# The attention's products as 64x32 tiles, with even and odd heads half a slot apart

## What was changed

Every product of the attention has 64 contraction rows and 32 columns of weights, so that two products, one on each half of the rows, are issued alternately. Even units use the lower half of the rows and odd units the upper half. The maximum is taken off by a product of its own (`less_maximum`). An odd unit begins in the second half of its slot and gets its maximum taken off at the start of the next slot. The weighed sum takes 224 of the 448 queries in each slot, and the two halves of the keys add into two banks, which VectorE joins at the end of a step (`add_context`). The ring of score units has three banks where it had four. The bias table is kept twice, with the lower and upper halves of its partitions exchanged in the second copy; VectorE makes it in two operations per strip, and DMAs from GpSimd's queue carry the exchanged halves. The rows of the maxima are copied once per step (`neg_rows`) where four copies were made before. The copies that set weights for the maxima beside the keys are gone, and those of the values are fewer. Left out below are the removed product functions, which stand in the kernel above, and renamed waits, layouts of loads and copies, and temporaries that share storage.

```diff
-            for r in range(NR):
-                pool.wait_ge(strip_split, r + 1)
-                for rows in (slice(0, 32), slice(BT, BT + 32)):
-                    nc.gpsimd.tensor_copy(w["bias"][rows, r], w["max_bias"][rows, r]).then_inc(high_copied, 1)
-            pool.wait_ge(high_copied, 2 * NR)
+            for strips in GROUPS_OF_STRIPS:
+                for r in strips:
+                    pool.wait_ge(strip_split, 2 * (r + 1))
+                    for within in range(2):
+                        rows = slice(within * BT, within * BT + 32)
+                        nc.gpsimd.tensor_copy(w["bias"][rows, within, r], w["max_bias"][rows, r]).then_inc(high_copied, 1)
+                pool.wait_ge(high_copied, 2 * (strips[-1] + 1))
+                group = slice(strips[0], strips[-1] + 1)
+                for within in range(2):
+                    made, other = slice(within * BT, within * BT + BT), slice((1 - within) * BT, (2 - within) * BT)
+                    pool.dma_start(w["bias"][other, within, group], w["bias"][made, within, group]).then_inc(w["bias_crossed"], 16)

...
                 for r in strips:
                     dve.wait_ge(strip_rounded, r + 1)
-                    nc.vector.tensor_tensor(block_rows(w["bias"][:, r]), near_rows(r), block_rows(w["max_bias"][:, r]),
-                                            ALU.subtract).then_inc(strip_split, 1)
+                    for within in range(2):
+                        rows = slice(within * BT + 32, within * BT + BT)
+                        nc.vector.tensor_tensor(block_rows(w["bias"][rows, within, r]), near_rows(r)[rows], block_rows(w["max_bias"][rows, r]),
+                                                ALU.subtract).then_inc(strip_split, 1)
...
-        ks = [sb(f"ks{g}", [128, HG, TOK], F16) for g in range(NG)]
-        qs = [sb(f"qs{i}", [128, HG, CH], F16) for i in range(XB)]
+        ks = [sb(f"ks{g}", [128, HG // 2, TOK], F16) for g in range(NG)]
+        qs = [sb(f"qs{i}", [128, HG // 2, CH], F16) for i in range(XB)]
+        neg_rows = [sb(f"neg_rows{i}", [128, CH], F16) for i in range(2)]
+        pick = sb("pick", [128, HG, 32], F16)
...
-        EB, AB, CB = 0, 4, 7
-        RING, MAXIMA = 4, 3
+        EB, AB, CB = 0, 3, 6
+        RING, MAXIMA = 3, 3
...
         def weighed_at(s):

             n, i = divmod(s, NP)
+            whole, first, second = slice(0, CH), slice(0, CH // 2), slice(CH // 2, CH)
             if i in (0, 1) and n >= 1:
-                return [(n - 1, 23 + i)]
-            if 0 <= n < N and i >= 3 and i % 2:
-                return [(n, (i - 3) // 2)]
+                return [(n - 1, 23 + i, whole)]
+            if 0 <= n < N and i >= 3:
+                return [(n, (i - 3) // 2, first if i % 2 else second)]
             return []
...
+            def side_by_side(*products):
+
+                for quarter in range(4):
+                    for product, unit in products:
+                        product(unit, quarter, ps[32 * quarter:32 * quarter + 32])
+
+            def max_waits(mu):

                 mp, e = divmod(mu, 2)
                 n, i = divmod(mp, NP)
...
+
+            def maxima(mu, quarter, rows):
+
+                n, i = divmod(mu // 2, NP)
+                part, pair, first = half_of(mu), quarter % 2, i % NB * BT + quarter // 2 * 32
+                last = nc.tensor.matmul(rows[:, AB + mu % MAXIMA, 0:CH], qs[n % XB][part, pair, first:first + 32],
+                                        ks[n // NB % NG][part, pair, i // NB * CH:(i // NB + 1) * CH], start=True, stop=True)
+                if quarter == 3:
+                    last.then_inc(score_ready, 1)
+
+            def bias(unit, quarter, rows):
+
+                n, (t, j) = unit // 98, tile_and_head(unit)
+                bh, bw = key_blocks(t)[quarter // 2]
+                nc.tensor.matmul(rows[:, bank_of(unit), 0:CH], id64[half_of(j), j % 2 * 32:j % 2 * 32 + 32],
+                                 w["bias"][half_of(j), quarter % 2, n % NB - bh + NB - 1, NB - 1 - bw:2 * NB - 1 - bw, :],
+                                 start=True, stop=True)
+
+            def query_key(unit, quarter, rows):
+
+                n, (t, j) = unit // 98, tile_and_head(unit)
+                pair = j // 2 if t < 24 else quarter // 2
+                first = token0(*key_blocks(t)[quarter // 2]) + quarter % 2 * 32
+                nc.tensor.matmul(rows[:, bank_of(unit), 0:CH], ks[n // NB % NG][half_of(j), pair, first:first + 32],
+                                 qs[n % XB][half_of(j), pair, :], start=False, stop=True, skip_group_check=True)
+
+            def less_maximum(unit, quarter, rows):
+
+                n, (t, j) = unit // 98, tile_and_head(unit)
+                head = j if t < 24 else quarter // 2 * 2 + j
+                last = nc.tensor.matmul(rows[:, bank_of(unit), 0:CH], pick[half_of(j), head, :], neg_rows[n % 2][half_of(j), :],
+                                        start=False, stop=True, skip_group_check=True)
+                if quarter == 3:
+                    last.then_inc(exp_ready, 1)
+
+            def slot(s):
+
+                even, odd = 2 * s, 2 * s + 1
+                to_come = 2 * (s + AHEAD)
+                if s < 0:
+                    products = [(maxima, mu) for mu in (to_come - 1, to_come) if mu >= 0]
+                    for _, mu in products:
+                        max_waits(mu)
+                    side_by_side(*products)
+                    return
+
+                if s == 0:
+                    pe.wait_ge(w["bias_crossed"], 2 * len(range(0, NR, 3)) * 16)
+                products = []
+                if s < N * NP:
+                    emptied(pe, even)
+                    products.append((bias, even))
+                if s:
+                    products.append((less_maximum, odd - 2))
+                side_by_side(*products)
+
+                products = []
+                if s < N * NP:
+                    products.append((query_key, even))
+                if to_come - 1 < 2 * N * NP:
+                    max_waits(to_come - 1)
+                    products.append((maxima, to_come - 1))
+                side_by_side(*products)
+
+                for where in weighed_at(s):
+                    weigh(*where)
+
+                if s < N * NP:
+                    emptied(pe, odd)
+                    if s % NP == 0:
+                        pe.wait_ge(rows_copied, s // NP + 1)
+                    side_by_side((less_maximum, even), (bias, odd))
+                    products = [(query_key, odd)]
+                    if to_come < 2 * N * NP:
+                        max_waits(to_come)
+                        products.insert(0, (maxima, to_come))
+                    side_by_side(*products)
+
+            def weigh(n, t, queries):

                 g = n // NB % NG
-                if t == 0:
+                begins = t == 0 and queries.start == 0
+                if begins:
                     if n:
-                        pe.wait_ge(ctx_copied, n)
+                        pe.wait_ge(ctx_added, n)
                     else:
                         pe.wait_ge(folded_in, 17)
...
-                    v0 = (t * HEADS + head_place(g * HG + j)) * VW
-                    last = nc.tensor.matmul(ps[32 * j:32 * j + 32, CB, 0:CH], v[:, v0:v0 + 32], p[unit % PB][:],
-                                            start=t == 0, stop=t == KTILES - 1, skip_group_check=True)
-                last.then_inc(pv_done, 1)
+                    v0 = (t * HEADS + g * HG + j) * VW
+                    for half in range(2):
+                        keys = half_of(half)
+                        last = nc.tensor.matmul(ps[32 * j:32 * j + 32, CB + half, queries], v[keys, v0:v0 + 32], p[unit % PB][keys, queries],
+                                                start=begins, stop=t == KTILES - 1, skip_group_check=True)
+                if queries.stop == CH:
+                    last.then_inc(pv_done, 1)
...
-                if s < 0:
-                    maxima(s + AHEAD)
-                elif n < N:
-                    scores(s, s + AHEAD)
-                for where in weighed_at(s):
-                    weigh(*where)
+                if s <= N * NP:
+                    slot(s)
+                else:
+                    for where in weighed_at(s):
+                        weigh(*where)
...
                 elif what == SIDE_ROWS:
                     act.wait_ge(side_ready, number + 1)
-                    if m == 0:
-                        act.wait_ge(beside_set[2], 2 * XB)
-                    if m >= XB:
-                        act.wait_ge(exp_ready, (m - XB + 1) * NP * 2)
-                    for e in range(2):
-
-                        beside = slice((1 - e) * BT, (1 - e) * BT + HG)
-                        for j in range(e, HG, 2):
-                            last = nc.scalar.copy(qs[m % XB][beside, j, :], ps[beside, bank, 0:CH])
-                    last.then_inc(rows_copied, 1)
+                    if m >= 2:
```

(96 more changed lines are left out.)

## The computation

```python
q, k, v = proj(wq, bq), proj(wk, bk), proj(wv, bv)          # [B, heads, S, 16]
scores = jnp.einsum('bhqd,bhkd->bhqk', q, k) / jnp.sqrt(jnp.float32(d_k))
scores = scores + _spatial_bias_matrix(spatial_bias, H, W)[None, None]
attn = jax.nn.softmax(scores, axis=-1)
ctx = jnp.einsum('bhqk,bhkd->bhqd', attn, v)
...
out = ctx @ wo + bo
resid = out + x_seq                                         # then a layer norm with gamma and beta
```

## Baseline

| | |
|---|---|
| time, median of 3 runs | 1300.64 us (1300.21 to 1301.88) |
| the profiled execution | 1300.64 us; span of its slowest core 1298.8 us |
| TensorE busy (matmuls) | 1215.4 us, 94% of the span |
| VectorE busy | 945.7 us, 73% |
| ScalarE busy | 775.1 us, 60% |
| GpSimd busy | 120.8 us, 9% |
| chain that ended last, by engine | PE 73%, issue 6%, DVE 5%, ACT 3% |

### Its profile

The page is one execution under the profiler, slowest core; times in us unless marked ns, Lnnn a source line. Parts: engine busy times, 40 slices in busy tenths (PEclk is TensorE's granted clock), DMA queues, the critical chain, the costliest instruction groups (busy, mean ns, idle before and its releaser), DMA issues.

```text
span 1298.8 us, 49076 instructions; the slowest of 8 cores (1286.1 to 1298.8 us)
## 1 busy us (share of the span) xinstructions
PE 1215.4 (94%) x20074; PEld 410.5 (32%) x20074; DVE 945.7 (73%) x3133; ACT 775.1 (60%) x1591; POOL 120.8 (9%) x117
## 2 busy tenths in 40 slices
PE   6799777999999999999999999999999999999995
PEld 3344431322223232323232322223232332323232
DVE  2443577788888888888888888888888888888213
ACT  1122125427677777777777777776767667676772
POOL 0222136400000000000000000000101010020210
PEclk9899865559999999999999999999999999999997
DMA  7826114500000000000000000000000000000000
GB/s 173 156 69 94 49 56 129 135 2 3 3 18 3 14 7 11 10 11 10 10 10 10 11 3 18 3 18 3 18 10 17 10 3 25 3 18 3 17 10 8
DMA packets 33686, 38.38 MB, mean 30 GB/s; under 512 B 8353, under 2 KB 30518, under 8 KB 33334
## 3 DMA queue, kind: packets, MB, share of 16 engines
q1 hardware_dynamic: 32710, 33.50, 10.9%
q10 hardware_dynamic: 752, 1.74, 0.8%
HBM read 26.63 MB, written 8.58 MB: 27 GB/s over the span
## 4 chain that ended last, share of the span: by engine, by line
PE 73%; issue 6%; DVE 5%; ACT 3%; POOL 0%; ACTq 0%; DVEq 0%
PE l_ps L863 24%; PE l_ps L898 19%; PE l_ps L832 13%; PE l_ps L847 12%; ACT qs L1005 2%; PE l_ps L911 1%; DVE neg_max L1063 1%; DVE summed L1051 1%; PE l_ps L914 1%; PE l_ps L926 1%; ACT branch_rows L1015 1%; PE l_ps L930 1%; DVE partial L1051 1%; PE l_ps L927 1%; ACT ctx_raw L1023 0%
## 5 line engine op out<-in xcount | busy, mean ns | idle before, releaser
L1051 DVE CUSTOM_DVE_ANT_0 summed<-l_ps,max_bias 128x448 f16<-128x448 f32 x1372 | 798.3, 622 | 155.3 <-PE l_ps L832 153.1
L1015 ACT ACTIVATE branch_rows<-l_ps 128x448 f32<-128x448 f32 x1372 | 669.0, 542 | 290.1 <-PE l_ps L863 284.9
L863 PE MATMUL l_ps<-qs,ks 128*32 128x448 f16 x5488 | 386.8, 359 | 0.0
L898 PE MATMUL l_ps<-branch_rows,v 128*32 128x448 f32 x2800 | 324.2, 539 | 4.6 <-ACT ctx_raw L1023 4.4
L832 PE MATMUL l_ps<-ks,qs 64*32 64x448 f16 x5488 | 292.8, 371 | 12.5 <-DVE partial L1051 12.1
L847 PE MATMUL l_ps<-bias,id 64*32 64x448 f16 x5488 | 260.1, 356 | 6.7 <-ACT qs L1005 3.6
L832 PEld LDWEIGHTS l_ps<-ks,qs 64*32 64x32 f16 x5488 | 101.4, 90 | 289.5 <-DVE partial L1051 273.8
L863 PEld LDWEIGHTS l_ps<-qs,ks 128*32 128x32 f16 x5488 | 82.9, 94 | 216.9 <-issue 216.9
L847 PEld LDWEIGHTS l_ps<-bias,id 64*32 64x32 f16 x5488 | 77.9, 89 | 159.2 <-issue 121.2
L1051 DVE DVE_READ_ACCUMULATOR2_ANT partial<- 128x1 f32 x1372 | 113.8, 83 | 0.0
L898 PEld LDWEIGHTS l_ps<-branch_rows,v 128*32 128x32 f32 x2800 | 83.0, 110 | 61.9 <-ACT ctx_raw L1023 10.1
(11 more groups left out here) (106 smaller groups left out, 488.6 us busy)
## 6 DMA issues: line engine op xcount, KB each, us to landing
stacks_scratch<-ctx SPq DMA_DIRECT2D x28, 224.0 KB, 2.5
near<-planes_scratch SPq DMA_DIRECT2D x64, 78.0 KB
qs<-stacks_scratch SPq DMA_DIRECT2D x28, 112.0 KB, 2.7
recip<-inverse_scratch SPq DMA_DIRECT2D x52, 56.0 KB, 2.0
samples<-in_z_h SPq DMA_DIRECT2D x2, 784.0 KB, 9.7
samples<-in_z_w SPq DMA_DIRECT2D x2, 784.0 KB, 16.6
mlp_t<-in_mlp_h_t SPq DMA_DIRECT2D x1, 1568.0 KB, 25.7
x_t_sb<-in_x_t SPq DMA_DIRECT2D x1, 1568.0 KB, 26.5
```

Source lines behind the costliest of these rows:

```text
L863: last = nc.tensor.matmul(ps[32 * quarter:32 * quarter + 32, bank_of(unit), 0:CH], ks[g][:, heads[h], first:first + 32], qs[n % XB][:, hea ...
L898: last = nc.tensor.matmul(ps[32 * j:32 * j + 32, CB, 0:CH], v[:, v0:v0 + 32], p[unit % PB][:], start=t == 0, stop=t == KTILES - 1, skip_gr ...
L1015: nc.scalar.activation(p[unit % PB][:], ps[:, bank_of(unit), 0:CH], ACT.Exp).then_inc(exp_done, 1)
L1051: nc.vector.tensor_tensor_reduce(summed[unit % 2][:], ps[:, AB + unit % MAXIMA, 0:CH], bias.rearrange("p s t -> p (s t)"), 1.0, LOWEST, AL ...
```

## Measured

Change in run time: -0.27%.

The changed kernel takes 1297.24 us (median of 8 runs) against 1301.37 us for the kernel before (8 runs): ratio 0.9973, 95% interval 0.996 to 0.9986. The ratio and its interval leave out four runs that took over 3% longer (one after, three before), a slower state that both kernels show. The forecast was 1222 us, between 1165 and 1305 us. The direction is the one that was forecast, the size is a small part of it.

What follows compares the result with a forecast made beforehand. The prediction took TensorE to bound the attention: slots falling from 1.43 to 1.30 us save 88 us over 686 slots, less 10 us lost on the bias table and joined sums, giving 1222 us, between 1165 and 1305 us.

Steps and rivals of the forecast that it cites:

- TensorE's array bounds the attention: Attention's steady stretch: TensorE busy 98.74 of 100 us, against 84.68 us for VectorE and 71.60 us for ScalarE.
- the switches of row size cost about 0.10 us each and go away: TensorE's groups: maxima followed by 128-row products take 0.30 us against 0.20 us for 64x32 products; the change removes the switches.
- a slot lasts as long as its groups on the array: Attention slot: four product groups, 0.80 us, plus half a weighed sum, 0.43 us, and some 0.07 us extra: 1.30 us.
- The saving of 88 us: Attention: slots shortened from 1.43 to 1.30 us, 0.13 us saved in each of 686 slots.
- about 10 us would be lost outside the slots: Bias table's 13 more operations (about 1.15 us, partly hidden) and joining sums at 14 steps, less fewer copies: 10 us net.
- The other side that was named: Three score banks and a 0.54 us exponential close a 2.2 us chain; slots stay 1.45 us, near 1320 us; slower: 0.20.
- VectorE at 1.20 us per slot comes next: Attention slots: after TensorE's work is shortened, VectorE is the next floor, at 1.20 us per slot.

## Afterwards

### Why the gain was forecast some twenty times too large

**The main cause.** The change made TensorE's work on the array shorter, and then TensorE ran out of instructions. It needs 96 instructions per slot (a slot makes two units of scores, and the attention has 686 slots) where it needed 58, and they reach it in packets of 256 that come, on average, no faster than one per 3.7 to 3.8 us: 1.41 us per slot, almost what the slot took before (1.435 us). With the same banks, exponentials and slots and 81 instructions per slot (half of the keys left out of the weighed sum on one half of the rows; the other half stays as long, and the commonest slot stayed at 1.13 us) the kernel took 1193.37 us; with the bias of odd units left out and the weighed sum untouched, 88 per slot, 1233.12 us; with the sums whole and the products for the maxima and of keys and queries cut in two, 113 per slot and no more moving columns, 1433.07 us. On top of that the attention started 20 us later where 10 us had been allowed, so that on the average of the cores 21.6 us won in the slots were all but given back.

**That TensorE's array bounds the attention: right for the kernel before.** Its slots of 0.99 and 1.75 us took turns without stops, and a packet of instructions lasted it 6.43 us. What a reader should take from its page, though, is one number more: 40,148 TensorE instructions in 160 packets, a supply with a limit of its own.

**That the switches of row size cost about 0.10 us each and go away: right, and the array gained more than forecast.** The slots without a stop take 1.13 us where the old ones averaged 1.37 us; 1.30 us had been forecast. The switch stood in the trace of the kernel before as 0.30 us from the products for the maxima to the 128-row products, against 0.20 us between groups of 64 rows. The Trainium skill, "TensorEngine Tiling (Array Packing)", Key Properties, states that changing the tiling mode drains TensorE; the trace agrees with it by those 0.10 us.

**That a slot lasts as long as its groups on the array, 0.80 us of products and 0.50 us of half a weighed sum: the step that failed.** The prediction saw that the half sums have twice the weight loads and priced that as about 0.07 us per slot. On the array it cost nothing: a half sum took 0.38 us from its start to the next group, less than half of the old 0.85 us. But each float32 product is two weight loads and two matmuls (2,800 of each for 1,400 products in the kernel before), so eight of them in each slot, and a separate product to take off the maximum, brought 38 instructions more per slot. At 3.75 us per 256 each instruction costs 0.0146 us, and 96 of them 1.41 us. The supply of instructions, a term that the sum did not have, puts the slot 0.11 us above the forecast 1.30 us and 0.28 us above the slot that the array could do. Over 686 slots the forecast saving of 88 us became 14 us on the slowest cores and 21.6 us on the average of the eight.

The saving of 88 us was also too large by its own rows. It set 1.30 us, a sum of groups, against 1.43 us, a mean over all slots that holds some 45 us spent at the ends of steps. The same rows add up to 0.99 and 1.75 us for the old slots, 1.37 us on average; against that, 1.30 us saves 0.07 us per slot or some 48 us.

**How the trace shows it.** TensorE pauses for about 0.7 us, mostly in the middle of groups that wait for nothing and with "issue" as the cause, and 144 of 253 pauses stand exactly 256 instructions after the one before. The queue named "instruction" has as many packets as TensorE has instructions divided by 256, to within one, in every kernel of this case, once its semaphore instructions are counted too (spare ones included). The Trainium skill, "Advanced Engine Details and Errata", ISA Cache, gives a cache line of 16 KB, or 256 instructions; the 16 KB of the packets and the distance of the pauses agree with it. How many such lines TensorE holds no run here shows.

**That about 10 us would be lost outside the slots: half of it.** On the slowest cores the first exponential starts 11.0 us later, which looks right by the luck of which cores they are. On the average of the eight cores it starts 20.1 us later, at 303.9 us, and in four further kernels with the same beginning at 303 to 308 us (before: 283.8 us). The bias table's subtractions on VectorE went from 14.7 to 32.6 us in all; on average the last of them ends 13.6 us later and the first products for the maxima start 13.4 us later (200.7 to 214.1 us), so most of the added work was not hidden. The other 6.7 us pass between these and the first exponential, 83.1 us before and 89.8 to 89.9 us after on each core, and no run took them apart.

**The other side that was named, three banks that hold the slot at 1.45 us: not what held it.** Three banks let slots of 1.13 us through. They do bind once slots are uneven: with the weighed sum whole in every second slot the stops vanished, but TensorE waited 55.9 of 200 us for ScalarE before it took off a maximum, and the kernel took 1276.86 us.

**That VectorE at 1.20 us per slot comes next: about right.** With half of the keys left out of the weighed sum (81 instructions and 1.25 us per slot) VectorE was busy 193.63 of 200 us.

### What to carry to other kernels

Before an engine's work is cut into smaller instructions, count the instructions per unit of work and set them against the rate at which they can be supplied; here 256 TensorE instructions came, on average, at best every 3.7 us, so a change that saves array time and adds instructions can give all of it back. Pauses with no semaphore behind them, at a fixed distance in instructions rather than in time, are the sign. To test it, leave out instructions on a part of the engine that others outlast, so that the work's length stays and only the count falls. And where the time is that of the slowest of several cores, read gains and losses on the average of the cores too, as another core can become the slowest.

### What the runs showed of the hardware that was not expected

A stop looks like one round of refilling: over 119 stops of more than 0.4 us in the changed kernel that stand 256 matmuls and weight loads apart with one packet between them, the packet started 1.14 us after TensorE went on (medians), took 1.18 us, and TensorE went on again 1.39 us after it had landed, 3.75 us in all. TensorE stopped only 3.04 us after it had gone on, so the packet had landed some 0.7 us before the stop, and what fills the rest of the 1.39 us is open. With the products cut in two (113 instructions per slot) the round was 3.74 us. That a packet isn't asked for until the last one is in use is what this suggests; it was not tried apart.

Spare TensorE instructions that only count up a semaphore, 16 in each slot, added 0.078 us each, more than five times the 0.0146 us that an instruction costs in supply (one run).

In the kernel before, the attention took 983.6 to 984.6 us on all eight cores; once the supply of instructions set the slot, it took 957.1 to 970.4 us, with packets every 3.75 us on the fastest core and every 3.81 us on the slowest. Why they differ was not tried.
